# A Perceiver block on Trainium2: the slot stage's tail in another order, with the down product in it tile by tile; activation tables loaded ahead; two of three semaphore clears left out

## The chip, the cores and the metric

The kernel runs on the eight cores of one Trainium2 chip. Each core takes 16 of the 128 batch entries, with all the weights, and the cores exchange nothing. The metric is the device time in microseconds of the slowest core. An engine is called by its name in the text and by its short name in the rows: TensorE (PE, its weight loads PEld), VectorE (DVE), ScalarE (ACT), GpSimd (POOL), SyncE (SP, which only issues transfers here).

## What is computed

Three residual sublayers on x of 32 rows by 256 columns per batch entry; each sees the layer norm of x.

1. Cross attention over 257 context rows, 16 heads, with rotary embedding, low-rank queries and keys and an output projection.
2. Slot attention ("ABC"): 16 heads with 64 slots each. Slot weights come from exp of a clipped projection, divided by their running sum; one running product gives the scores of the slots, their softmax gives the weights, a second running product gives the head's output. That is divided by its root mean square, multiplied by a gated projection and projected back.
3. A mixture of experts, which this change touches most:

```
h      = x @ down_w + down_b                       # 256 -> 128
gate, chosen = softmax / top 2 of (x @ router_w + router_b - cost)
out    = sum over the chosen experts of gate * (gelu(gelu(h) @ w1 + b1) @ w2 + b2)
out   += 0.1 * (gelu(gelu(h) @ shared_w1 + b1) @ shared_w2 + b2)
result = out @ up_w + up_b + gelu(x) @ core_w + core_b
```

All experts are computed for all rows and weighted by a coefficient that is zero for those not chosen. Their hidden widths (128 to 512) make 20 chunks of 128 columns, with the shared one 21.

## The kernel before

A core has 512 rows (16 entries of 32), that is 4 tiles of 128 rows. The kernel is written for each engine by hand: every engine has its own list of instructions, in an order written out in the code, and semaphores make it wait for the others. There is no planner; what stands in an engine's list behind a waiting instruction waits with it. There are four blocks, each a function with its own block of the five lists:

- `make_queries` (q_ in names, L69 on): queries and rotated keys.
- `attend` (a_, L419): 64 units, one for a batch entry and four pairs of heads; `over_units` shifts the parts of a unit against each other as in a pipeline. A unit is: scores on TensorE (L527), row maximum on VectorE (L656), Exp with the row sum on ScalarE (L594), the division (L681), a transpose (L538). In steps 5 and later a piece of the next stage's weights is split into two halves per step (L609, L662, L664); the pieces that belong to Wo are multiplied by `half_norm`, which VectorE computes from norm_w in L648, at the head of its list, after the DMA of norm_w.
- `slot_attention` (s_, L729): 16 units, one for a tile and a group of four heads; unit u is tile u % 4 of group u // 4. `LAST` is 15. The loop of `over_units` runs through the pipeline's full steps, and the rest, the tail, is written out at the end of each engine's list. In the tail the last four units complete the four tiles of x one after the other. The names that the change moves: `project(u)` (TensorE, L959) multiplies a unit's turned heads with Wo; it waits for `added`, the add of the unit before. `add_out(u)` (VectorE, L1275) adds it to x. `moments_of(i)` (VectorE, L1281) takes mean and variance of tile i, `tile_root(i)` (GpSimd, L860) the inverse root, `final_row(i)` (VectorE, L1289) the normed rows, `turn_final(i)` (TensorE, L990) their transpose, `keep_final(i)` (ScalarE, L1179) its copy rows_t and gelu_x, its Gelu. `core_product(i)` (TensorE, L998) multiplies gelu_x with core_w for tiles 0 to 2, `add_core(i)` (VectorE, L1294) adds it to x. `square(u)`, `mean_of(u)`, `root_of(u)`, `scale_heads(u)`, `turn_heads(u)`, `keep_heads(u)`, `low_heads(u)` are the way of a unit's heads from the head product to `project`: sums of squares (ScalarE), mean (VectorE), root (GpSimd), scaling (VectorE), transpose (TensorE), and the split of the result into a high part (ScalarE) and a low part (VectorE). `mix(lo, hi)` (TensorE, L1022) are small products on the weights alone that fill holes.
- `experts` (e_, L1425): TensorE starts with the down product for all 512 rows (L1487), the core product of tile 3 (L1493) and the router's products (L1497). ScalarE makes gelu_h from it and rounds it to gelu_high (L1552, L1554), VectorE makes the rest gelu_low (L1584). A chunk n is then `hide(n)`, three products with the split w1 into a bank of two, Gelu by ScalarE (L1559), and four products with w2 (L1517). TensorE issues `hide(n + 2)` behind the w2 products of chunk n. After chunk 1 ScalarE takes the Exp of the router's logits (L1562), which VectorE uses for a long chain of small operations up to the coefficients; they are needed from chunk 6.

Products whose operands must be exact are split into a high and a low half (`split_product`, L71 to L73, three matmuls each).

Between two blocks stands `semaphores_end()` (L1665): GpSimd clears the semaphores that the block used, and a barrier of all engines follows (L1667, L1668). The block itself ends with a barrier too (lines L83, L428, L738, L1430 in the rows). Activation functions are grouped in table sets; the load of a set (ACT_TABLE_LOAD) is put by the compiler ahead of the activation that needs another one.

## Time and profile before

| | us |
|---|---|
| three runs, median (lowest to highest) | 445.38 (444.88 to 445.86) |
| the profiled execution | 444.76 |
| its span, from first to last instruction, core 7, the slowest | 443.0 |
| the spans of the other cores | 438.3 to 442.5 |

| engine | busy, us | share of the span |
|---|---|---|
| PE | 395.8 | 89% |
| PEld | 294.1 | 66% |
| DVE | 278.3 | 63% |
| ACT | 218.5 | 49% |
| POOL | 150.7 | 34% |

The blocks of core 7 begin at about 0, 97, 204 and 392. The shares are means over four blocks with different limits. A row of the chain of waits or of the timeline has the start in microseconds from the span's start, the duration, the engine, the line of the kernel, what is written and read, how many instructions are merged into it (x4), and in brackets the engine's idle time before it with what ended it. Matmuls are pipelined: their ends are modelled and overlap the next one's start.

### The profile page before, as it was taken

The page shows a single profiled execution, that of the slowest core. Times are in us where ns is not written, and L with a number is a line of the kernel's source. Part 1 is how long each engine was busy: PE and PEld are TensorE (multiplying, and loading weights), DVE is VectorE, ACT ScalarE, POOL GpSimd, SP SyncE. Part 2 cuts the span into 40 slices and gives each one's busy share as a digit, 9 for nine tenths or more (in the row PEclk, how much of TensorE's full clock was granted, in tenths as well). Part 3 has the DMA queues.
Part 4 walks back from the last instruction along what each step waited for, and adds up shares of the span by engine and source line. Part 5 has one row for each costly group of instructions (what it writes and reads, how often), then busy time and mean ns, then how long its engine had stood idle before and what let it go on. Part 6 is the DMA issues. An engine that isn't in the chain of part 4 may idle for free. (4 is left out here: it accounts for less than half of the span.)

```text
span 443.0 us, 11250 instructions; the slowest of 8 cores (438.3 to 443.0 us)
## 1 busy us (share of the span) xinstructions
PE 395.8 (89%) x4389; PEld 294.1 (66%) x4389; DVE 278.3 (63%) x661; ACT 218.5 (49%) x608; POOL 150.7 (34%) x155
## 2 busy tenths in 40 slices
PE   1899899977999988978999999999999989779996
PEld 1554444345666666746777878888888776547984
DVE  3266867657896969652476776777777786615232
ACT  2353343336784847442446565556555564326431
POOL 1077687643000020000364474455455453120000
PEclk9999999985999999999999999999999999969999
DMA  7927100007600000002300050031003000000001
GB/s 192 273 93 249 36 3 1 0 7 234 222 3 1 1 0 3 1 0 80 136 1 4 28 188 3 4 122 55 4 2 127 4 1 4 0 1 1 1 0 47
DMA packets 6311, 23.62 MB, mean 53 GB/s; under 512 B 2175, under 2 KB 3892, under 8 KB 5236
## 3 DMA queue, kind: packets, MB, share of 16 engines
q1 hardware_dynamic: 5972, 22.84, 16.0%
q8 instruction: 35, 0.57, 0.5%
q14 instruction: 16, 0.13, 0.1%
q10 hardware_dynamic: 288, 0.08, 0.1%
HBM read 22.39 MB, written 0.52 MB: 52 GB/s over the span
## 5 line engine op out<-in xcount | busy, mean ns | idle before, releaser
L886 POOL TENSOR_TENSOR group_low<-staging,group_high 128x512 fp32r<-128x512 f32 (+1 forms) x18 | 33.4, 1868 | 36.1 <-ACT group_high L1235 36.1
L538 PE MATMUL a_weight_ps<-ident,a_weights 128*86 128x128 f32 x192 | 28.9, 290 | 5.1 <-DVE a_weights_t L669 5.1
L305 PE MATMUL q_big_ps<-q_q_full,staging 128*96 128x512 f32 x64 | 30.5, 599 | 2.9 <-ACT q_q_full L214 1.5
L391 DVE TENSOR_TENSOR q_straight<-q_big_ps,q_crossed 96x512 f32<-96x512 f32 x32 | 20.5, 679 | 19.5 <-POOL q_crossed L255 19.4
L594 ACT ACTIVATE a_weights<-a_score_ps,a_peak 128x257 f32<-128x257 f32 x64 | 29.5, 468 | 3.3 <-DVE a_peak L656 3.2
L71 PE MATMUL s_vg_ps<-group_low,rows_high 128*128 128x512 f32 x64 | 28.0, 438 | 1.7 <-ACT s_values L1215 1.7
L255 POOL TENSOR_TENSOR q_crossed<-q_crossed,sin_q 96x1024 f32<-96x1024 f32 x10 | 23.6, 2360 | 16.2 <-ACT q_crossed L224 16.2
L1341 DVE RECIPROCAL s_inv_z<-s_s_ps 128x256 f32<-128x256 f32 x16 | 28.0, 1748 | 0.0
L538 PEld LDWEIGHTS a_weight_ps<-ident,a_weights 128*86 128x86 f32 x192 | 20.4, 128 | 11.1 <-issue 9.1
L656 DVE TENSOR_REDUCE a_peak<-a_score_ps 128x2 f32<-128x514 f32 x32 | 21.9, 687 | 6.2 <-PE a_score_ps L527 6.2
L1152 ACT ACTIVATE s_prob<-s_ok 128x256 f32<-128x256 f32 x16 | 6.7, 417 | 38.5 <-DVE s_ok L1306 38.4
L376 DVE TENSOR_TENSOR q_big_ps<-q_big_ps,cos_q 96x1024 f32<-96x1024 f32 x16 | 19.6, 1223 | 9.6 <-ACT q_crossed L224 9.2
L582 ACT ACTIVATE a_weights_t<-a_weight_ps 86x384 f32<-86x384 f32 x32 | 15.6, 487 | 19.8 <-PE a_weight_ps L538 19.7
L73 PE MATMUL s_vg_ps<-group_high,rows_high 128*128 128x512 f32 x64 | 25.4, 396 | 0.0
L1335 DVE SCALAR_TENSOR_TENSOR s_heads<-s_head_ps,s_root,s_gate 128x128 f32<-128x128 f32 x60 | 16.9, 344 | 13.4 <-POOL s_root L858 11.6
L72 PE MATMUL s_vg_ps<-group_high,rows_low 128*128 128x512 f32 x64 | 25.2, 393 | 0.0
L624 POOL TENSOR_TENSOR rstd<-moments,minus_half 128x1 f32<-128x1 f32 x3 | 1.7, 560 | 68.2 <-DVE moments L698 68.2
L553 PE MATMUL a_context_ps<-a_weights_t,keys 86*64 86x256 f32 x192 | 24.2, 387 | 0.7 <-ACT a_weights_t L582 0.7
L1559 ACT ACTIVATE e_hidden<-e_hidden_ps,e_b 128x512 f32<-128x512 f32 x21 | 14.3, 687 | 19.6 <-PE e_hidden_ps L73 19.6
L1517 PEld LDWEIGHTS e_y_ps<-staging,e_hidden 128*128 128x128 f32 x168 | 21.6, 191 | 3.4 <-ACT e_hidden L1559 1.7
L1517 PE MATMUL e_y_ps<-staging,e_hidden 128*128 128x128 f32 x168 | 22.4, 277 | 0.9 <-ACT e_hidden L1559 0.8
L858 POOL TENSOR_TENSOR s_root<-s_mean_sq,minus_half 128x4 f32<-128x4 f32 x16 | 16.2, 1012 | 15.9 <-DVE s_mean_sq L1321 15.8
(276 smaller groups left out, 1145.8 us busy)
## 6 DMA issues: line engine op xcount, KB each, us to landing
staging<-in_slot_w SPq DMA_DIRECT2D x4, 2304.0 KB, 11.6
staging<-in_wq SPq DMA_DIRECT2D x4, 512.0 KB, 7.2
fold_w<-in_xwo_t SPq DMA_DIRECT2D x1, 2048.0 KB, 10.3
staging<-in_ffn_a SPq DMA_DIRECT2D x1, 1856.0 KB, 8.7
staging<-in_wkq SPq DMA_DIRECT2D x4, 384.0 KB, 7.8
staging<-in_ffn_b SPq DMA_DIRECT2D x1, 1344.0 KB, 7.5
staging<-in_ctx SPq DMA_DIRECT2D x2, 576.0 KB, 15.1
fold_w<-in_fold SPq DMA_DIRECT2D x1, 1024.0 KB, 11.7
```

The costliest lines, as they stand in the source:

```text
L71: pe.matmul(out, high, moving_low, start=start, stop=False, **options)
L72: pe.matmul(out, low, moving_high, start=False, stop=False, **options)
L73: return pe.matmul(out, high, moving_high, start=False, stop=stop, **options)
L255: pool.tensor_tensor(crossed[h % 2][:, :, :, :], crossed[h % 2][:, :, :, :], over_batches(rotation["sin_q"][:, :, :]), ALU.mult).then_inc( ...
L305: last = pe.matmul(big_ps[h % 2][0:QC, c, :], wkq_raw[k % 2][:, j, c * QC:(c + 1) * QC], q_full[h % 2][:, :], start=True, stop=True)
L538: last = pe.transpose(weight_ps[0:LN, e, c * P:(c + 1) * P], weights[u % NW][:, e, c * LN:(c + 1) * LN], ident[:, :])
L553: last = pe.matmul(context_ps[e * CD:(e + 1) * CD, 0:NJ * P], keys[:, b, c, :], weights_t[b % 2][:, e, c, :, :].rearrange("p j r -> p (j r ...
L594: last = act.activation(weights[u % NW][:, e, 0:L], score_ps[u % 2][:, e, 0:L], ACT.Exp, bias=peak[:, u % NW, e:e + 1], accum_out=total[:, ...
L656: dve.tensor_reduce(peak[:, u % NW, :], score_ps[u % 2][:, :, 0:L], X, ALU.max, negate=True).then_inc(s["peak_ready"], 1)
L886: pool.tensor_tensor(low, part_of(staging[m % 2], part), high.bitcast(F32), ALU.subtract).then_inc(low_ready[part], 1)
L1341: dve.reciprocal(inv_z[u % 2][:, :], s_ps[:, 256:256 + GM]).then_inc(s["inv_z_ready"], 1)
L1517: last = pe.matmul(y[:, k * FL:(k + 1) * FL], hidden[n % 3][:, k * P:(k + 1) * P], w2[:, n, :], start=opens[n] and k == 0, stop=closes[n], ...
```

## The change

- `attend`: ScalarE begins with an Exp of one column into a spare tile. VectorE's `half_norm` moves from the head of its list into step 5 of the loop; the wait for it comes at the first piece that uses it.
- The semaphore clear and its barrier go behind `make_queries` and behind `slot_attention`; those behind `attend` stay, and clear the semaphores of both blocks so far.
- Slot stage: a Gelu of one column behind the last Exp. The down product is computed per tile in the tail (`down_product`), its Gelu and the rounding on ScalarE (`gelu_down`), the low part on VectorE (`low_down`), and gelu_high and gelu_low are handed to the experts. The final rows have two buffers. The tail's order changes on four engines: `project(14)` and `project(15)` no longer stand behind `turn_final(1)`.
- `experts` begins with `hide(0)` and `hide(1)`; the router's products and the core product of tile 3 follow.

```diff
@@ attend
+            act.activation(to_load[:, :], minus_half[:, 0:1], ACT.Exp)
             act.wait_ge(s["padded"], 1)
...
-            dve.wait_ge(s["norm_loaded"], 16)
-            dve.tensor_scalar(half_norm[:, :], norm_w[:, :], 0.5, None, ALU.mult).then_inc(s["half_norm_ready"], 1)
-            dve.wait_ge(s["half_norm_ready"], 1)
...
+                if t == first_piece_at:
+                    dve.wait_ge(s["norm_loaded"], 16)
+                    dve.tensor_scalar(half_norm[:, :], norm_w[:, :], 0.5, None, ALU.mult).then_inc(s["half_norm_ready"], 1)
@@ slot_attention
+        final = [rows, sb("final", [P, D])]
+        gelu_h = tanh
+        down_w = staging[0][:, FFN_COLUMNS[1]:FFN_COLUMNS[2]].rearrange("p (c n) -> p c n", c=DC)
@@ its tail, gpsimd
             over_z(LAST)
+            root_of(LAST - 1)
             tile_root(0)
-            root_of(LAST - 1)
             root_of(LAST)
@@ its tail, tensor
+            def down_product(i):
+                pe.wait_ge(group_loaded[0], 32)
+                pe.wait_ge(s["rows_t_ready"], i + 1)
+                pe.wait_ge(s["heads_ready"], units)
+                until(pe, s["gelu_h_ready"], i)
+                for c in range(DC):
+                    last = pe.matmul(head_ps[:, i * P:(i + 1) * P], down_w[:, c, :], rows_t[:, c, i * P:(i + 1) * P], start=c == 0, stop=c == DC - 1)
+                last.then_inc(s["h_done"], 1)
...
-            mix(10, 14)
+            mix(10, 13)
             project(LAST - 2)
-            turn_final(0)
-            mix(14, NCH)
             pe.wait_ge(s["prob_t_ready"], units)
             turn_heads(LAST - 1)
-            core_product(0)
+            turn_final(0)
+            mix(13, NCH)
             pe.wait_ge(s["heads_low_ready"], LAST - 1)
             turn_heads(LAST)
+            project(LAST - 1)
+            down_product(0)
+            project(LAST)
             turn_final(1)
-            project(LAST - 1)
+            core_product(0)
+            turn_final(2)
+            down_product(1)
             core_product(1)
-            project(LAST)
-            turn_final(2)
+            turn_final(3)
+            down_product(2)
+            down_product(3)
             core_product(2)
-            turn_final(3)
@@ its tail, scalar
+            def gelu_down(i):
+                mine = slice(i * P, (i + 1) * P)
+                act.wait_ge(s["h_done"], i + 1)
+                act.activation(gelu_h[:, mine], head_ps[:, mine], ACT.Gelu, bias=e_sb["down_b"][:, 0:1]).then_inc(s["gelu_h_ready"], 1)
+                act.wait_ge(s["gelu_h_ready"], i + 1)
+                act.activation(gelu_high[:, mine], gelu_h[:, mine], ACT.Copy).then_inc(s["gelu_high_ready"], 1)
...
             exp_prob(LAST)
+            act.activation(to_load[:, :], minus_half[:, 0:1], ACT.Gelu)
             keep_prob_t(LAST)
+            square(LAST - 1)
             keep_heads(LAST - 2)
-            square(LAST - 1)
             square(LAST)
-            keep_final(0)
             keep_heads(LAST - 1)
             keep_heads(LAST)
-            for i in range(1, NT):
+            for i in range(NT):
                 keep_final(i)
+                gelu_down(i)
@@ its tail, vector: final_row writes final[i % 2] and waits for new_rows_turned i - 1
+            mean_of(LAST - 1)
             moments_of(0)
+            eps_of(LAST)
             low_heads(LAST - 2)
-            mean_of(LAST - 1)
+            scale_heads(LAST - 1)
+            mean_of(LAST)
             final_row(0)
-            eps_of(LAST)
-            mean_of(LAST)
-            scale_heads(LAST - 1)
-            add_out(LAST - 2)
             scale_heads(LAST)
             low_heads(LAST - 1)
+            add_out(LAST - 2)
+            low_heads(LAST)
             moments_of(1)
-            low_heads(LAST)
             final_row(1)
-            add_core(0)
             add_out(LAST - 1)
             moments_of(2)
             final_row(2)
-            add_core(1)
             add_out(LAST)
             moments_of(3)
+            add_core(0)
+            final_row(3)
+            low_down(0)
+            low_down(1)
+            add_core(1)
+            low_down(2)
+            low_down(3)
             add_core(2)
-            final_row(3)
@@ experts, tensor
-            for c in range(DC):
-                last = pe.matmul(h_ps[:, :], down_w[:, c, :], rows_t[:, c, :], start=c == 0, stop=c == DC - 1)
-            last.then_inc(s["h_done"], 1)
+            hide(0)
+            hide(1)
... router's products, then the core product of tile 3
-            pe.wait_ge(s["gelu_high_ready"], 1)
-            pe.wait_ge(s["gelu_low_ready"], 1)
@@ perceiver_block
                 make_queries(...)
-                semaphores_end()
...
-        semaphores_end()
         experts(...)
```

## Rows read from the trace of the kernel before

**Rows 1.** Chain that ended last, core 7: start, duration, engine, tile, line.
```profile
391.92 3.75 PE e_h_ps L1487 x4
395.68 1.71 PE e_out_ps L1493 x4
397.38 1.90 PE e_turn_ps L1497 x16
...
399.62 0.24 PE e_hidden_ps L72
...
401.53 1.26 ACT L1562
...
403.07 1.28 ACT L1559
404.37 0.70 ACT e_hidden L1559
...
405.11 1.16 PE e_y_ps L1517 x8
...
406.96 0.89 PE e_y_ps L1517 x8
```

**Rows 2.** Instructions of the clear, the barrier and the exits: durations, first and last start.
```profile
L1667 POOLq EVENT_SEMAPHORE_RANGE_CLEAR  x3: 222/310/457, 96.2 to 391.1; - x3
L1668 ACTq EVENT_SEMAPHORE  x3: 17/17/17, 96.7 to 391.8; - x3
L83 ACTq EVENT_SEMAPHORE  x1: 17/17/17, 96.0 to 96.0; - x1
L738 ACTq EVENT_SEMAPHORE  x1: 17/17/17, 390.9 to 390.9; - x1
```

**Rows 3.** Timeline of core 7, start of the attention block.
```profile
97.06 0.39 PE L527 MATMUL a_score_ps<-keys_t,queries_low 64*128 64x258 f32 x2 [2.69 <-DVE a_weights L645]
...
98.76 0.15 DVE L648 TENSOR_SCALAR a_half_norm<-a_norm_w 128x1 f32<-128x1 f32 x1 [1.75 <-DMA a_norm_w<-in_norm_w]
98.95 1.29 DVE L656 TENSOR_REDUCE a_peak<-a_score_ps 128x2 f32<-128x514 f32 x2
...
99.72 1.28 ACT L594 ACT_TABLE_LOAD   x1 [4.71 <-DVE a_peak L656]
...
102.09 0.58 PE L527 MATMUL a_score_ps<-keys_t,queries_low 64*128 64x258 f32 x2 [2.53 <-ACT a_weights L594]
```

**Rows 4.** Stretches: length, busy PE, PEld, DVE, ACT, POOL, granted clock; core 7 twice, core 4.
```profile
97.00:113.00 16.00, 13.41 (x102) 10.10 (x102) 10.46 (x28) 9.34 (x31) 6.11 (x8) 0.57 0.62 183
392.00:398.00 6.00, 6.00 (x14) 3.58 (x15) 0.69 (x1) 1.32 (x2) 2.25 (x1) 0.52 0.00 1
...
97.00:113.00 16.00, 12.13 (x116) 9.07 (x116) 12.53 (x34) 11.22 (x38) 5.57 (x8) 0.79 0.88 278
```

**Rows 5.** Timeline: slot block's first product on cores 7 and 4, attention's on core 4.
```profile
204.13 0.36 PE L71 MATMUL s_qk_ps<-rows_low,group_high 128*128 128x256 f32 x1 [1.41 <-PEq L1668]
...
201.04 0.36 PE L71 MATMUL s_qk_ps<-rows_low,group_high 128*128 128x256 f32 x1 [1.41 <-PEq L1668]
...
95.94 0.39 PE L527 MATMUL a_score_ps<-keys_t,queries_low 64*128 64x258 f32 x2 [2.69 <-DVE a_weights L645]
```

**Rows 6.** Timeline of core 7, tail of the slot block.
```profile
370.41 0.38 ACT L1170 ACTIVATE s_prob_t<-s_slot_ps 128x256 f32<-128x256 f32 x1 [2.86 <-PE s_slot_ps L972]
...
375.71 1.48 PE L1030 MATMUL s_s_ps<-staging,e_spread 128*10 128x128 f32 x12
...
381.09 0.40 DVE L1292 TENSOR_SCALAR s_rows<-x_sb,moments,rstd 128x256 f32<-128x256 f32 x1
...
384.04 0.38 PE L71 MATMUL s_out_ps<-group_low,group_high 128*128 128x256 f32 x1
...
390.45 0.25 ACT L1258 ACTIVATE e_mix<-s_s_ps 10x128 f32<-10x128 f32 x1
```

**Rows 7.** Timeline of core 7, the router's last small step before Exp.
```profile
399.77 0.19 DVE L1591 TENSOR_TENSOR e_logits<-e_logits,e_peak 128x32 f32<-128x32 f32 x1
```

55 lines of the change are left out of this document (27 added, 28 removed).

## The prediction

> **What bounds the kernel now.** Four views in this order. First the chain that ended last: it starts only at 391.9, with the first matmul of the experts' block, and is TensorE almost without a break [rows 1]. So there a microsecond that leaves TensorE's stream, or comes forward at its start, is a microsecond of the total. It has one foreign piece: ScalarE changes its tables to Exp and back (401.53 and 403.07) and the third product with w2 waits for it until 405.11 [rows 1]. Second, the ends of the three blocks: all engines are released twice each time, once by the block's own exit and once more by the barrier behind the semaphore clear [rows 2]. Third, the timeline behind the first of these joints: TensorE has little to do until ScalarE's first Exp of the attention is through [rows 3]. Fourth, the granted clock: behind two joints TensorE runs at 1.2 GHz for a while (0.57 of full on the mean of 97 to 113, 0.52 in 392 to 398) and then returns to 2.4 GHz [rows 4]. Everything between these places follows its block's start and is not touched.
>
> The sum is made against the profiled execution: 444.76 us, of which 443.0 are the span of core 7; the median of the runs is 445.38, 0.62 more, and I carry gains over to it unchanged.
>
> **Joint 1, queries to attention.** The exit releases the engines at 96.0, the second barrier at 96.7 [rows 2]: leaving out clear and barrier starts the block 0.75 us earlier. VectorE then waited for the DMA of norm_w before its first row maximum: half_norm ran at 98.76, the maximum at 98.95 [rows 3]. The scores of unit 0 start at 97.06 and are six products of 0.1 us each (an estimate: the first two took 0.39 with their latency), so without this wait the maximum comes at about 97.75: 1.2 us. The wait now stands at step 5, some 20 us on, where the DMA has long landed; if it had not, only that step would stop. Then ScalarE loaded the Exp table after the maximum, 99.72 to 101.00, and only then ran the first Exp [rows 3]; the dummy Exp puts this load at about 96.1 to 97.5, beside the scores and the maximum, ahead of which ScalarE has nothing to do. That is 1.3 us. These three lie one behind the other, since the scores of unit 2 (102.09) wait for the Exp of unit 0: 0.75 + 1.2 + 1.3 = 3.25 us, and after that nothing in the block's start is late except TensorE itself.
>
> What is open is the clock. TensorE stands still for 2.69 us before 97.06 and is at 1.2 GHz soon after; it has another hole of 2.53 before 102.09 [rows 3]. In core 7 0.43 x 2 x 16 = 13.8 us are spent at half rate, in core 4 0.21 x 2 x 16 = 6.7 us [rows 4]. From first score to the next block's first matmul core 7 takes 204.13 - 97.06 = 107.07 us, core 4 201.04 - 95.94 = 105.10 [rows 5]. So 7.1 us less of low clock were worth 2.0 us, 0.28 per us. After the change the hole in front is 0.75 shorter and the one at 100 is gone. If the clock returned at the same moment as before, half of the 3.25 would be lost (work brought forward runs at half rate): 1.6 us. If it returns 3.25 earlier with the work: 3.25. If the low stretch becomes as short as core 4's: 5.2. I take 3.5, near the middle case, because TensorE is now busy without a hole, but all cores count and only one of eight had the short stretch.
>
> **Joint 2** stays, and its clear now covers the semaphores of two blocks. Three clears took 222, 310 and 457 ns, by the number of semaphores in the block [rows 2]. The kept one (222 before, the smallest) becomes as large as the largest or larger, with its drain: it costs 0.2 to 0.5 us, and I take 0.3.
>
> **The slot stage's tail.** I replayed it in the new order, instruction by instruction, with the durations that the same instructions have in the trace. Up to the head product of the last unit nothing moves. The Gelu table load goes behind the last Exp; ScalarE idled 2.86 us there before 370.41 [rows 6], so 1.3 + 0.2 are hidden. Without that cover it would push keep_prob_t of the last unit, and thereby the last head product, by 1.5. keep_heads of unit 13 goes behind four squares, about 1.1 later, and low_heads with it, just to where TensorE comes to ask for it: nothing lost, 0.3 if I am off. Then: before, project(14) stood behind turn_final(1), which waited for the row of 381.09, and project(15) began at 384.04 [rows 6]. Now project(14) runs from about 378.5; project(15) waits only for the add of project(14)'s output, which VectorE does after final_row(1), still at 381.1 + 0.4, so from 381.9. That is 2.1 us earlier. From there to the end of the block was 390.70 - 384.04 = 6.66 before (last ScalarE copy at 390.45 + 0.25) [rows 6], so the old work alone would end at 388.4. Into it come: four down products, each four records of 128 columns at 1.48 / 12 = 0.12 [rows 6], 0.5 us a tile; four pairs of a Gelu and a copy on ScalarE, 0.3 each (an estimate); one wait more per tile, keep_final(i) behind gelu_down(i-1), which waits for down_product(i-1), which on TensorE stands behind turn_final(i). My replay puts rows_t of the last tile at 388.6, its down product at 389.3, the last core product at 390.3 and its add at 390.8; gelu_high is ready at 390.0. So the block ends 0.1 later than before. All the time won goes into the new work: bounds 1.5 earlier and 3 later (a semaphore hop of 0.1 at each of some 15 handovers, and at worst 0.3 us more on each of four tiles).
>
> **Joint 3 and the experts.** The exit released at 390.9, the second barrier at 391.8 [rows 2]: 0.9 us. Then, before: down product 3.75, core product 1.71, router 1.90 [rows 1], two hidden products, two w2 products, two hidden products, and the wait for ScalarE's tables; w2 number 2 starts at 405.11. After: two hidden products at 391.1, three matmuls each; at 2.4 GHz 3 x 0.235 = 0.71, at half rate 1.4 [rows 1]. At half rate: 391.1 + 2.8 + 1.9 (router) + 1.7 (core) = 397.5, then w2 0.89, hidden 0.71, w2 0.89, hidden 0.71 = 400.7. ScalarE: router's result 395.8, three VectorE steps of about 0.2 (the third ran at 399.77 with 0.19, and the router's product ended at 397.38 + 1.90 = 399.3) [rows 1, 7] to 396.4, then 1.28 + 0.23 + 1.28 = 399.2, Gelu of hidden 2 by 399.9: before 400.7, so the change of tables is hidden now. Gain 405.11 - 400.7 = 4.4. All at 2.4 GHz: 391.1 + 1.4 + 1.9 + 1.1 (core, an estimate: the 1.71 were mostly at half rate) + 3.2 = 398.7, gain 6.4, and ScalarE is then just in time (398.5). The clock was at half from 391 until 397.4 [rows 4]. I take 4.8: half rate during the hidden products, full from about the core product on. It holds joint 3 and the tail's 0.1. Later the kernel is TensorE again, and the coefficients come 5 us earlier, as the chain does.
>
> Sum: 3.5 - 0.3 + 4.8 = 8.0 us; 444.76 - 8.0 = 436.8, and for the median 445.38 - 8.0 = 437.4.
>
> **A rule beside the rows.** The load at 403.07 takes 1.28 and so ends at 404.35, and the next activation begins at 404.37: a switch costs 1.28 and nothing else on ScalarE [rows 1]. The Trainium skill (ScalarE: Activation LUTs, What ACT_TABLE_LOAD costs) puts a drain of about 1380 ns on top of 1283 ns for each switch to another set. By that, the two loads that leave the path here would be worth 1.4 us more each, and the sum would be some 10.8 instead of 8.0; I go by the rows, which show no such gap.
>
> **Rivals.**
> (a) The clock is kind: the low stretch of the attention is core 4's, and TensorE does not fall before the experts. 5.2 - 0.3 + 6.4 = 11.3: 434.1. For it: the tail now has down products where TensorE stood idle. Against: all eight cores fell at both joints. 0.2.
> (b) The tail is late by 2 to 3 us through the new handovers per tile, each of which crosses TensorE, ScalarE and back. 3.5 - 0.3 + 4.8 - 2.5 = 5.5: 439.9. Nothing in the trace shows the new order, so this is the least certain step. 0.2.
> (c) Squares are not served by the tables of Gelu, so that square(14) loads the old tables again and the first Gelu loads Gelu's: 2 x 1.3 us in the middle of the tail, 8.0 - 2.6: 440.0. The trace has squares only with Exp's tables loaded; but it has Copy and Tanh under both. The Trainium skill (ScalarE: Activation LUTs, Table sets: the hidden batching unit) names relu, copy, identity and abs as the cheap functions that every set carries, which leaves Square open. 0.03.
> (d) The other side: TensorE falls to 1.2 GHz within the tail, at the wait for the last two units' heads, and stays there through tile-by-tile work that is too thin until well into the experts. Lost is at most half of each such microsecond. To be slower than before it must eat 8 us, 16 us more of low clock on TensorE's path: from about 378 to 400, after which the experts' products are dense. Just at that point it is 445.5; with the attention's gain at its lower end 447. 0.04.
>
> **Numbers.** Forecast 437.4 with 0.53, its own range 436 to 439. The range of 8 in 10 runs from (a) to beyond (b) and (c): 434.2 to 440.8. Faster by over 0.2% (0.9 us, about what a measurement of this kernel can tell from no change): everything but (d) and a tail worse than thought twice over: 0.93. Within: 0.03. Slower: 0.04.
>
> **What would show it.** Each step right: in joint 1 no idle of TensorE over 0.5 us between the first scores and the third unit's, the Exp load before 97.5 counted from a block start at 96.0; one L1667 clear of 0.4 us or more; the tail's last activation within 1 us of 390.7 less the 3.2 won before; the first hidden product 0.3 us after it; both table loads of the experts beside TensorE at work, and w2 number 2 about 9.6 us after the block's start instead of 13.2. Wrong: TensorE idle before each turn_final(i) or down_product(i) adding up to 2 us or more in the tail; a fourth or fifth table load; a clock still at half 10 us into the attention or 6 us into the experts.

## The result, and the profile after

The changed kernel takes 435.46 us (435.07 to 436.01, four runs) against 445.13 of the kernel before on the same chip: ratio 0.9782, 95% interval 0.9764 to 0.9799. That is 9.7 us, where 8.0 were forecast. The profiled execution took 435.60, its slowest core, number 3, has a span of 433.3; core 7, which the rows of before show, has 433.1.

First the chain of waits of the kernel after, core 3 (start, duration, engine, tile, line). It answers to [rows 1].

```profile
388.32 0.47 PE e_hidden_ps L71
...
389.94 1.68 PE e_turn_ps L1530 x16
391.62 0.97 PE e_out_ps L1535 x4
392.58 0.89 PE e_y_ps L1545 x8
...
394.18 0.89 PE e_y_ps L1545 x8
...
395.75 0.89 PE e_y_ps L1545 x8
```

It begins as before with the first product of the experts' block, 3.6 us earlier than on core 7 of [rows 1], and is TensorE alone: ScalarE's two table loads are gone from it. The core product takes 0.97 where it took 1.71, the third w2 product starts at 395.75 instead of 405.11.

The same place in the timeline of the kernel after, core 7; the bracket has the engine's idle time before the row and what ended it.

```profile
387.04 0.25 ACT L1285 ACTIVATE e_mix<-s_s_ps 10x128 f32<-10x128 f32 x1
388.11 0.47 PE L71 MATMUL e_hidden_ps<-gelu_low,w_high 128*128 128x512 f32 x1 [0.86 <-PEq L741]
...
389.56 1.84 PE L1530 MATMUL e_turn_ps<-e_router_w,rows_t 128*128 128x8 f32 x16
390.46 1.28 ACT L1586 ACT_TABLE_LOAD   x1
391.26 1.11 PE L1535 MATMUL e_out_ps<-staging,gelu_x 128*128 128x256 f32 x4
392.11 0.23 ACT L1586 ACTIVATE e_prob<-e_logits 128x32 f32<-128x32 f32 x1 [0.37 <-DVE e_logits L1612]
...
392.36 1.28 ACT L1583 ACT_TABLE_LOAD   x1
...
395.38 0.83 PE L1545 MATMUL e_y_ps<-staging,e_hidden 128*128 128x128 f32 x6
```

TensorE is idle 0.86 us at joint 3. The first load lies wholly beside the router's and the core product, and there is no gap ahead of 395.38. In the kernel before the idle stretch was 2.25 us, core 7:

```profile
391.92 1.19 PE L1487 MATMUL e_h_ps<-rows_t,staging 128*128 128x512 f32 x1 [2.25 <-PEq L1668]
```

The tail of the slot stage, same core; it answers to [rows 6].

```profile
376.87 0.60 PE L1022 MATMUL s_head_ps<-rows_t,staging 128*128 128x128 f32 x4
...
379.13 0.36 PE L71 MATMUL s_out_ps<-group_low,group_high 128*128 128x256 f32 x1 [1.66 <-DVE x_sb L1306]
...
385.70 0.68 PE L1022 MATMUL s_head_ps<-rows_t,staging 128*128 128x128 f32 x4 [1.12 <-ACT rows_t L1201]
386.22 1.03 PE L1013 MATMUL s_pair_ps<-staging,gelu_x 128*128 128x256 f32 x4
```

And the opening of attention, same core; it answers to [rows 3].

```profile
95.44 1.28 ACT L571 ACT_TABLE_LOAD   x1 [1.01 <-PEq L83]
...
95.71 0.48 PE L527 MATMUL a_score_ps<-keys_t,queries_low 64*128 64x258 f32 x2 [1.93 <-DVE a_weights L647]
...
96.66 1.33 DVE L654 TENSOR_REDUCE a_peak<-a_score_ps 128x2 f32<-128x514 f32 x2 [1.01 <-PE a_score_ps L527]
96.73 0.20 ACT L571 ACTIVATE a_to_load<-minus_half 128x1 f32<-128x1 f32 x1
...
97.45 0.48 ACT L596 ACTIVATE a_weights<-a_score_ps,a_peak 128x257 f32<-128x257 f32 x1 [0.52 <-DVE a_peak L654]
...
98.53 0.58 PE L527 MATMUL a_score_ps<-keys_t,queries_low 64*128 64x258 f32 x2 [0.20 <-ACT a_weights L596]
```

From the first scores to those of unit 2 it is 2.82 us, against 102.09 - 97.06 = 5.03 in [rows 3], and TensorE is idle 0.20 us ahead of them instead of 2.53. On the cores whose clock was still up there (0 and 4) this gap is 0.83 and 0.78 us: at 2.4 GHz TensorE is through with the products ahead of it sooner.

Last the clock, in stretches of the kernel after, core 7 (length, busy PE, PEld, DVE, ACT, POOL, granted clock, DMA); it answers to [rows 4].

```profile
97.00:113.00 16.00, 15.61 (x130) 11.46 (x128) 13.34 (x35) 10.88 (x39) 4.95 (x7) 0.72 0.75 232
386.00:392.00 6.00, 5.14 (x34) 4.40 (x33) 1.12 (x5) 3.53 (x7) 2.38 (x1) 1.00 0.02 4
```

At joint 1 TensorE still falls to 1.2 GHz. At joint 3 it stays at 2.4 GHz on all eight cores; before, all eight fell.

**How to measure the parts.** The time is that of the slowest core, and which core is slow varies from run to run. The mean of the eight cores' spans is steadier: for the kernel before it was 441.15, 441.17 and 441.16 us on three chips, while its slowest core on those chips averaged 445.7, 443.8 and 444.0. So parts are given as mean spans, with the time beside it where it matters. The kernel before has 441.2; the kernel after, in a run of its own, 432.0 (431.7 to 432.2 over four executions). In some executions (up to four of seven of one kernel) the cores of one die, or of both, were slowed as a whole at a lower clock; they are left out everywhere.

Each number in the next table is the mean over the eight cores of one profiled execution, worked out from TensorE's timeline. "Attention" runs from the first scores to the slot stage's first product, joint 2 included; "slots" from there to the last slot matmul; "joint 3" from there to the first w2 product; "rest" from there to the end of the span.

| kernel | first scores at | attention | slots | joint 3 | rest |
|---|---|---|---|---|---|
| before | 96.24 | 106.62 | 185.27 | 10.76 | 42.17 |
| after (first run) | 95.85 | 105.09 | 185.41 | 4.96 | 40.92 |
| after (own run) | 95.93 | 105.22 | 185.11 | 4.97 | 40.86 |
| after, third clear back | 95.36 | 105.63 | 185.14 | 5.92 | 41.07 |
| before, no third clear | 96.73 | 106.72 | 185.29 | 9.03 | 42.14 |
| before, attention part alone | 95.69 | 105.37 | 185.27 | 10.14 | 42.09 |
| after, down product in experts | 95.41 | 104.93 | 183.19 | 6.86 | 42.06 |
| after, no clear at joints | 95.68 | 103.66 | 184.95 | 4.96 | 40.84 |
| that with filled opening | 95.59 | 102.09 | 185.10 | 4.97 | 40.87 |

So the 9 us lie in three places: 0.4 ahead of the first scores and 1.5 in attention, 5.8 at joint 3, 1.3 in the experts' rest. The 0.4 is the least sure: with the same code up to that point, the first scores stood anywhere from 95.36 to 95.93.

### The profile page after: what moved, and what is told of

Same layout as the page of the kernel before. It is cut to its first block and busy times, and to the rows that moved or that the text cites. A ratio compares the mean times of both kernels' runs of the same rounds, so it can differ in the third digit from the quotient of the medians.

```text
span 433.3 us, 11264 instructions; the slowest of 8 cores (430.9 to 433.3 us)
## 1 busy us (share of the span) xinstructions
PE 391.3 (90%) x4401; PEld 293.5 (68%) x4401; DVE 279.6 (65%) x664; ACT 219.5 (51%) x616; POOL 150.7 (35%) x155
## 5 line engine op out<-in xcount | busy, mean ns | idle before, releaser
L684 DVE TENSOR_SCALAR a_weights<-a_weights,a_inverse 128x257 f32<-128x257 f32 x64 | 22.1, 387 | 1.1
## 6 DMA issues: line engine op xcount, KB each, us to landing
staging<-in_slot_w SPq DMA_DIRECT2D x4, 2304.0 KB, 10.8
```

The lines of the kernel that those rows point to most:

```text
L684: last = dve.tensor_scalar(weights[u % NW][:, e, 0:L], weights[u % NW][:, e, 0:L], inverse[:, u % NW, e:e + 1], None, ALU.mult)
```

## Experiments at joint 3

**The third clear put back into the kernel after.** Two theories for the clock that no longer falls at joint 3: the shorter idle stretch (T1), or what TensorE does on both sides (T2).

```diff
+        semaphores_end()
         experts(nc, sem, stored, out, x_sb, rows_t, ...)
```

> The changed kernel with the clear and barrier of joint 3 (slot attention to experts) put back, and nothing else. The changed kernel took 435.5 us, 9.7 us under the kernel before, and no core's granted clock fell to 1.2 GHz at joint 3. Theory T1: the clock stays up because TensorE's idle stretch at joint 3 is 0.86 us instead of 2.25; with the clear back the stretch is about 1.8 us, the clock falls again within some microseconds of the joint on most cores, and the kernel costs 0.93 us for the clear plus about 2 us for some 6 us of experts at half rate: 438.4 us (437.8 to 439.0). Rival T2: the clock stays up because of what TensorE does on both sides of the joint (down products in the tail, first hidden products straight after it); the granted clock stays at 1.00 from 370 us on, and only the clear itself is paid: 436.4 us (436.0 to 436.8).

Measured: 437.1 us, mean span 433.4. The time lies between the two ranges; the clock decides, for T2: the idle stretch doubled and the clock stayed up on all eight cores. Its core 7, the first hidden product and the stretch behind it:

```profile
389.34 0.47 PE L71 MATMUL e_hidden_ps<-gelu_low,w_high 128*128 128x512 f32 x1 [1.81 <-PEq L1689]
...
389.30:397.30 8.00, 7.96 (x55) 7.37 (x55) 3.76 (x19) 5.33 (x7) 2.38 (x1) 1.00 0.01 3
```

Joint 3 became 5.92 - 4.97 = 0.95 us longer: that is the clear and its barrier, and nothing else. (The mean span is 1.4 up; attention, where the clock of single cores varies, see below, has 0.4 to 0.5 of that.)

**The third clear alone out of the kernel before.**

```diff
-        semaphores_end()
         experts(nc, sem, stored, out, x_sb, rows_t, ...)
```

> The kernel before with the clear and barrier of joint 3 alone left out; tail and experts otherwise as before, so the whole down product, its Gelu, the copy of its high half and the low half still open the experts. T1: the idle stretch at the joint shrinks from 2.25 to about 1.3 us and the clock stays at 2.4 GHz over the joint, gain 0.93 + about 2 = 3 us, 442.1 us. T2: the later idle stretches of the experts' opening are still there and the clock falls as before, gain 0.93 us alone, 444.2 us (443.9 to 444.5).

Measured: 442.8 us, mean span 439.3, 1.8 under the kernel before. Between the two times expected: joint 3 is 1.73 shorter, 0.95 by the clear and 0.8 by shorter slow stretches (3.4 us on all eight cores, where six of eight had 6.7 in the kernel before). But the clock still falls, with an idle stretch of 1.32 us, shorter than the 1.81 that did no harm in the run above. Core 7, first expert product and the stretch behind it:

```profile
390.21 3.26 PE L1487 MATMUL e_h_ps<-rows_t,staging 128*128 128x512 f32 x4 [1.32 <-PEq L738]
...
390.20:398.00 7.80, 7.70 (x31) 5.07 (x31) 1.26 (x4) 2.07 (x4) 2.34 (x1) 0.78 0.02 3
```

So T1 does not explain the clock by itself. Counted over the last 7.9 us ahead of the first expert product, the two kernels are about as busy (4.56 us of TensorE here, 4.72 with the clear put back, 5.54 in the kernel after, 3.64 in the kernel before); what differs is the tail, its order and the down products in it, and what opens the experts.

**The new tail, but the down product whole in the experts.** PE list, the other engines likewise:

```diff
@@ slot_attention, tail, tensor
-            down_product(0)
...
-            down_product(1)
...
-            down_product(2)
-            down_product(3)
@@ experts, tensor
-            hide(0)
-            hide(1)
+            for c in range(DC):
+                last = pe.matmul(h_ps[:, :], down_w[:, c, :], rows_t[:, c, :], start=c == 0, stop=c == DC - 1)
+            last.then_inc(s["h_done"], 1)
 (router's products, core product of tile 3)
+            pe.wait_ge(s["gelu_high_ready"], 1)
+            pe.wait_ge(s["gelu_low_ready"], 1)
+            hide(0)
+            hide(1)
```

> The changed kernel with the down product, its Gelu, the copy of its high half and its low half back at the head of the experts, whole; the new order of the tail, the second row buffer, both table loads and the clears as in the changed kernel. It parts the reordering from the moved product. If the tail's gain is the order's (project(15) no longer behind turn_final), the tail without the four down products is 1 to 1.5 us shorter than the changed kernel's 18.8 from the last head product to the block's end, and the experts cost what they cost in the kernel before without its third clear (9.0 from the slot stage's last matmul to the first w2 product, then 42.1, against 4.96 and 40.9): 5.3 less 1.2, mean span 436.0. Rival: the tail's length is not TensorE's and the down products lay in its gaps: the tail is as long, mean span 437.3. And if the denser tail holds the clock by itself (TensorE idle less before the joint), the experts keep 2.4 GHz in this run too and it is 435.

Measured: mean span 432.5, time 436.0 (435.6 to 437.0): only 0.5 (spans) to 1.2 us (sum of the table's last three columns) behind the kernel after. All three times expected were too high, even the lowest, which had the right reason: that the tail holds the clock by itself. The slot part is 1.9 to 2.2 us shorter, as expected. But joint 3 costs 6.86, not the 9.0 of the run before, because the clock stays up here as well:

```profile
381.24 1.95 PE L1518 MATMUL e_h_ps<-rows_t,staging 128*128 128x512 f32 x4 [0.78 <-PEq L741]
...
387.96 1.28 ACT L1587 ACT_TABLE_LOAD   x1
...
389.50 1.28 ACT L1584 ACT_TABLE_LOAD   x1
...
391.53 1.16 PE L1542 MATMUL e_y_ps<-staging,e_hidden 128*128 128x128 f32 x8 [0.77 <-ACT e_hidden L1584]
```

The down product takes 1.95 at 2.4 GHz; it took 3.26 in the run before and 3.75 in [rows 1]. The wait for ScalarE's tables is back (0.77), which is most of the 1.2 us that "rest" is longer. So the order of the tail (the second row buffer and `project(14)`, `project(15)` no longer behind `turn_final`) carries most of the gain at joint 3; moving the down product adds 0.5 to 1.2. Here TensorE is idle for 0.78 us at the joint and not 1.32 as in the run before; the new order with the down product in the experts and a longer idle stretch was not tried. Three of the eight cores fell inside the tail here, behind TensorE's wait of 2.1 us for `project(15)` (0.84 to 0.87 over 380 to 388, back at 2.4 GHz before the joint), as two had in the kernel before (0.82 and 0.92 there); with the down products in the tail none did.

**When the clock fell.** T2 names the work on both sides of the joint. The traces of the kernels with the old tail leave only the side ahead of it. Core 7 of the kernel before, its last two slot products on TensorE, then the stretch around the last of them and the one just ahead of the experts' first product at 391.92:

```profile
387.30 1.10 PE L1007 MATMUL s_pair_ps<-staging,gelu_x 128*128 128x256 f32 x4 [0.97 <-issue]
389.24 0.44 PE L995 MATMUL s_pair_ps<-ident,s_rows 128*128 128x128 f32 x2 [0.84 <-DVE s_rows L1292]
...
389.60:390.80 1.20, 0.07 (x1) 0.00 (x0) 0.00 (x0) 0.95 (x3) 0.00 (x0) 1.00 0.00 0
390.95:391.90 0.95, 0.00 (x0) 0.01 (x1) 0.00 (x0) 0.00 (x0) 0.00 (x0) 0.50 0.00 0
```

The clock was down before the experts began. So it was on all eight cores, by 0.4 to 1.5 us, and by 0.2 to 1.3 us in the run with the attention part alone (below), which has the old tail too. In the run without the third clear it fell 0.02 to 0.34 us ahead of the first expert product on five cores, and 0.3 to 0.7 us behind it on three. What opens the experts cannot have brought about a fall that came before it. Ahead of the joint the old tail has idle stretches of 0.97 and 0.84 us with 1.1 us of work between them and 0.44 behind; the new one has a single stretch of 1.12 (385.70 above) with 1.5 us of work behind it.

Not settled: which feature of the old tail makes the clock fall. It is neither the length of the last idle stretch alone (first two runs) nor what stands behind the joint.

## Experiments in attention

**The attention part alone, on the kernel before**: first clear and barrier out, Exp's table ahead, `half_norm` in step 5.

```diff
@@ perceiver_block, behind make_queries
-                semaphores_end()
@@ attend, scalar, first
+            act.activation(to_load[:, :], minus_half[:, 0:1], ACT.Exp)
@@ attend, vector
-            dve.wait_ge(s["norm_loaded"], 16)        # and half_norm: to step 5
```

> The kernel before with only the attention part of the change: first clear and barrier out, Exp's table loaded ahead, wait for norm_w moved to the first piece. By the prediction's sum: joint 1 1.0 us, attention 3.5, joint 2's larger clear -0.3: 4.2 us faster, 440.9 us. By the trace of the changed kernel (first score to the first matmul after joint 2 is 1.5 us shorter on the mean of the cores, 2.0 on core 7, joint 2's 0.38 included, and 0.75 for the clear beside it): 2.3 to 2.8 us faster, 442.5 us; and if the time that attention gives back to its own longer slow-clock stretch is larger still, 1.5 us faster. The granted clock at joint 1 falls to 0.5 in all cases.

Measured: 442.6 us, mean span 438.95, 2.2 under the kernel before. The time ratio, 0.9891 (0.9843 to 0.9938), would say 4.9 us, but on this chip the kernel before had, in six of seven executions, one core with a span of 445.9 to 446.6 where the mean was 441.2 (median time 447.98), so I go by the mean: it is next to the 2.3 to 2.8 estimated from the kernel after's trace, and the prediction's 3.5 - 0.3 did not hold. The 4.2 of the expectation counts the barrier of joint 1 twice, since the 3.5 contains it. (In the execution of the table 0.6 of its 2.5 lie at joint 3, where the clock varied too.)

**Each of the two undone alone, in the kernel after.** First the Exp of one column:

```diff
-            act.activation(to_load[:, :], minus_half[:, 0:1], ACT.Exp)
```

> The changed kernel without the first of its two table loads: no dummy Exp at the head of attention, so ScalarE loads Exp's tables behind the first row maximum. Prediction's term: 1.3 us on every core, mean span 433.3 against 432.0 of the changed kernel. Rival: part of it comes back, since the cores fell to 1.2 GHz either way and the slow stretch covers less work when TensorE stands idle in it: 0.5 to 0.9 us, mean span 432.5 to 432.9.

Then VectorE's wait and scaling back at the head of its list:

```diff
+            dve.wait_ge(s["norm_loaded"], 16)
+            dve.tensor_scalar(half_norm[:, :], norm_w[:, :], 0.5, None, ALU.mult).then_inc(s["half_norm_ready"], 1)
+            dve.wait_ge(s["half_norm_ready"], 1)
             def step(t, at):
...
-                if t == first_piece_at:
-                    (the same wait and scaling)
```

> The changed kernel with VectorE's wait for norm_w and its scaling back at the head of attention. Prediction's term: 1.2 us, mean span 433.2. In the changed kernel the first maximum runs 1.0 us after the block's first score and norm_w's DMA is issued at 95.44, with 1.7 us from issue to the product in the kernel before, so the maximum would start 0.9 to 1.2 us later. Rival: with Exp's load already beside it the wait is partly hidden (the load itself ends only at 96.7 us): 0.6 to 0.8 us, mean span 432.7.

Measured, against 432.0 and 435.6 of the kernel after: without the preload mean span 432.2 and time 437.2; with norm_w first mean span 432.5 and time 437.8. So on the mean core the preload is worth 0.2 and the moved wait 0.5, on the slowest 1.6 and 2.2. All the gains expected were higher, though the 0.6 to 0.8 of the second rival nearly held. The 0.2 cannot be told from nothing: mean spans of single executions lie 431.3 to 432.2 in the kernel after and 431.8 to 433.1 without the preload, and the intervals of the two time ratios overlap. Two cores of the run without the preload, number 0 and number 1 (load, scores of unit 2, first product of the slot stage, then the clock over 96 to 112), show where the gain goes:

```profile
96.65 1.28 ACT L594 ACT_TABLE_LOAD   x1 [2.73 <-DVE a_peak L652]
99.02 0.58 PE L527 MATMUL a_score_ps<-keys_t,queries_low 64*128 64x258 f32 x2 [1.76 <-ACT a_weights L594]
199.47 0.35 PE L71 MATMUL s_qk_ps<-rows_low,group_high 128*128 128x256 f32 x1 [1.78 <-PEq L1687]
96.00:112.00 16.00, 13.87 (x128) 10.27 (x126) 13.26 (x34) 11.97 (x39) 5.88 (x8) 0.79 0.80 247
...
97.27 1.28 ACT L594 ACT_TABLE_LOAD   x1 [3.02 <-DVE a_peak L652]
99.64 0.58 PE L527 MATMUL a_score_ps<-keys_t,queries_low 64*128 64x258 f32 x2 [1.48 <-ACT a_weights L594]
202.39 0.36 PE L71 MATMUL s_qk_ps<-rows_low,group_high 128*128 128x256 f32 x1 [1.78 <-PEq L1687]
96.00:112.00 16.00, 14.52 (x113) 10.85 (x110) 10.58 (x27) 9.75 (x32) 6.25 (x9) 0.58 0.76 241
```

From the scores of unit 2 on, the first needs 199.47 - 99.02 = 100.45 us and the second 102.75. Their slow stretches are 0.21 x 2 x 16 = 6.7 and 0.42 x 2 x 16 = 13.4 us. So on these two cores the load behind the maximum costs its 1 us in the opening (3.8 to 4.1 us from first scores to unit 2 instead of 2.8), but on some cores a shorter slow stretch gives it back, and on others a longer one adds to it. In the kernel after all eight cores lie between 104.6 and 106.6 for attention, here between 104.2 and 106.8, with norm_w first between 104.4 and 107.2.

**A filler at joint 1.** Can the clock be held?

```diff
@@ make_queries, tensor, at the end
             over_heads(step)
+            for _ in range(3):
+                pe.matmul(big_ps[1][0:QC, 0, :], wkq_raw[1][:, 0, 0:QC], q_full[1][:, :], start=True, stop=True)
```

> The changed kernel with three matmuls added (96x512, result read by nobody) at the end of the query stage's TensorE list, where TensorE is idle from 93.8 us to the stage's end at 95.2; they wait for nothing and lie beside ScalarE's and VectorE's last copies. In the changed kernel the granted clock fell to 0.5 at 96 us and came back at about 106 on core 7, some 10 us. If it falls because TensorE stands idle for 1.9 us at this joint, then with 0.5 us of idle it stays at 1.00 there and attention's first 10 us run at full rate: TensorE is busy over 90% of them and bound by its clock in part, worth by the 2.5 us that 13.8 us of half rate were priced at about 1.5 to 2.8 us, 433.0 us. Rival: attention's opening itself (waits for the peak and the exponent between products) lets the clock fall whatever is before it: no gain, 435.5 us, or 435.8 if the last filler delays the stage's end.

Measured: 436.7 us, mean span 431.8: no gain, partly for a reason of its own. Core 3:

```profile
92.95 2.81 PE L344 MATMUL q_big_ps<-q_q_full,staging 128*96 128x512 f32 x6
...
96.31 0.39 PE L529 MATMUL a_score_ps<-keys_t,queries_low 64*128 64x258 f32 x2 [0.54 <-DVE a_weights L649]
...
96.00:112.00 16.00, 12.82 (x138) 9.48 (x140) 13.69 (x39) 12.17 (x41) 6.35 (x8) 1.00 0.70 217
```

Each matmul is two records of 0.47 us, so the three take 2.81 and hold the stage back by 1 us. Against that, three of eight cores never fell, the other five fell at about 100 instead of 96, and five of the eight (the three, and two that were slow for only 3.4 us) ran attention in 103.05 to 103.09 us instead of 105.1.

**A shorter filler**, one of 512 and one of 128 columns (against the run before):

```diff
-            for _ in range(3):
-                pe.matmul(big_ps[1][0:QC, 0, :], ..., q_full[1][:, :], ...)
+            for columns in (512, 128):
+                pe.matmul(big_ps[1][0:QC, 0, 0:columns], ..., q_full[1][:, 0:columns], ...)
```

> The changed kernel with a shorter filler than the three matmuls tried before: those took 2.81 us and held the query stage's end 1.45 us back, while the cores whose clock stayed up ran from the first scores to the first matmul after joint 2 in 103.05 us instead of 104.6 to 105.1. This one is a matmul of 512 columns and one of 128 (0.94 + about 0.25 us), which end at the stage's own end and hold nothing back. Theory: the clock is held by TensorE having work in the stretch, so the filler brings the first scores back to where the changed kernel has them and keeps the gain behind: mean span 430.0 to 430.8 us, 1.1 to 1.8 under the changed kernel. Rival: with 0.8 us of idle at the joint the clock falls at once as without a filler, mean span 431.8.

Beside it ran the kernel after itself:

> The changed kernel itself once more, as the measure for the three runs beside it. Mean span over the eight cores 431.8 us (431.5 to 432.2), as in its first four runs; time 435.1 to 436.5.

Measured: filler 435.7 us, mean span 432.3; kernel after 435.6, 432.0. Nothing gained. The idle stretch at the joint is 0.69 us and holds nothing back, but the clock falls all the same, only later: 3.2 to 4.7 us behind the first scores, where in the kernel after beside it seven cores fell within 1.3. Over 96 to 100 it was 0.79 to 1.00 by core, instead of 0.50 to 0.74, and over 100 to 104 it was 0.50 to 0.85. So neither theory was right: it does not fall at once, and the idle stretch is not all that makes it fall. What is left, argued and not yet shown here, are the gaps of the opening itself.

Why nothing was gained although six of the eight slow stretches were shorter (6.7 us instead of 10.2): what a slow stretch costs depends on when it begins. In the profiles of these two runs, the first filler's and the kernel after's first, attention took

| slow stretch, us | begins behind the first scores, us | attention, us | cores |
|---|---|---|---|
| none or 3.4 | - or 2.6 | 103.05 to 103.09 | 5 |
| 6.7 | 3.3 to 4.7 | 104.5 to 105.1 | 7 |
| 10.2 | 0.1 to 1.3 | 104.6 to 105.1 | 13 |
| 10.2 | 2.9 to 3.3 | 105.8 to 106.0 | 5 |
| 13.5 | about 0 | 106.6 | 2 |

With the clock up throughout (core 1 with the first filler), TensorE was busy for 1.60 of the 3 us from 96 on, and for 2.81 of the 3 us from 108 on: early it has time to spare, and a low clock costs less. So a short late stretch cost as much as a long early one.

**No clear at any joint.** GpSimd clears the semaphores of the finished stage while the others work in the next, and no barrier follows.

```diff
@@ attend, gpsimd, behind its rotations
+            nc.clear_and_free_semaphores(of_before)    # those of make_queries
@@ slot_attention, gpsimd, first
+            nc.clear_and_free_semaphores(of_before)    # those of attend
@@ perceiver_block
-            semaphores_end()
```

> The changed kernel with the last clear and its barrier at joint 2 gone too: GpSimd clears the query stage's semaphores in the middle of attention, and attention's at the head of the slot stage, beside the other engines' work, and no barrier follows. In the changed kernel this clear is 507 ns, its drain 188, and TensorE's wait for the barrier ended 1.79 us after its last work, of which the block's own exit took about 0.5. Theory: 1.1 to 1.3 us off the path on every core, mean span 430.6 us. Rival: GpSimd's rotations in attention or its first root in the slot stage come late by the clear's 0.5 us and someone waits for them: under 0.5 us gained.

Measured: 434.5 us, mean span 430.9, 1.1 under the kernel after, as expected. TensorE's idle stretch at joint 2 goes from the 1.79 us of the kernel after to 0.79.

**All together**: the short filler, one of 256 columns at the end of attention, and no clears.

> The short filler at joint 1, one matmul of 256 columns (0.47 us) as a filler at the end of attention, where TensorE is idle while VectorE adds the last output, and no clear at joint 2 as in the run before this: the version meant to beat both kernels. If the parts add up: 1.1 to 1.8 from the clock at joint 1, 1.2 from the clear, and up to 0.3 on the mean where the clock fell at joint 2 (two of eight cores in the changed kernel's profile): mean span 428.6 to 429.5 us, time 432 to 433 us. If the parts get in each other's way (the clock falls later instead, as it did at 100 us on five of eight cores with the long filler), 430.5 us.

Measured: 434.1 us, mean span 430.8, the second case of the expectation. That is the run before and nothing more; the fillers at the joints added nothing. The clock fell on all eight cores again, 3.5 to 4.3 us behind the first scores.

**The opening's own gaps filled**, on the version without clears and with the short filler:

```diff
@@ attend, tensor
+            def fill(n):
+                for _ in range(n):
+                    pe.matmul(context_ps[:, 0:256], ident[:, :], omap[:, 0, :], start=True, stop=True)
             def step(t, at):
+                if t == 1:
+                    fill(2)
...
                     until(pe, s["keys_low_ready"], b + 1 - TURNED)
+                    if u == 2:
+                        fill(2)
                     until(pe, s["weighed"], u - 1)
```

> The version without any clear at the joints (mean span 430.9, time 434.5), plus the short filler at the end of the query stage and four matmuls of 256 columns (0.47 us each at 2.4 GHz) in the gaps of attention's opening: two while TensorE waits for the first exponent (idle 0.95 us before the third unit's scores), two ahead of the keys' transposes at step 1 (idle 0.88). The short filler alone put the fall to 1.2 GHz off by 2 to 5 us and won nothing, so the fall comes from the opening's own gaps. Theory: with the gaps filled the clock stays at 1.00 through attention on most cores; the cores that kept it with the long filler needed 103.05 us from the first scores to joint 2's end against 105.1, so 1.5 to 2 us: mean span 429.1 (428.8 to 429.6), time 432.5, the fastest of all versions. Rival: the fall needs less than these gaps (the later ones of 0.2 to 0.4 us do), or comes behind the filled stretch all the same; then the fillers, at 0.94 us each at 1.2 GHz, cost 0.5 to 1.5 us: mean span 431.4 to 432.4.

Measured: 432.1 us (431.9 to 432.1, three executions), ratio to the kernel before 0.9685 (0.9624 to 0.9746), mean span 428.7, just under the lowest expected: the fastest of all, 3.4 us under the kernel after and 13 under the kernel before. The clock stayed up on all eight cores; the two pairs of fillers in the opening are what this run has and the one before it has not, apart from the filler at the end of attention. Which of the two pairs does it was not tried, nor whether the short filler is needed. Core 6, opening, slot stage's first product, and the stretch:

```profile
98.15 1.13 PE L511 MATMUL a_context_ps<-omap,ident 128*128 128x256 f32 x4
99.21 0.39 PE L537 MATMUL a_score_ps<-keys_t,queries_low 64*128 64x258 f32 x2
...
101.63 1.03 PE L511 MATMUL a_context_ps<-omap,ident 128*128 128x256 f32 x4
...
198.76 0.36 PE L71 MATMUL s_qk_ps<-rows_low,group_high 128*128 128x256 f32 x1 [0.78 <-PEq L430]
...
96.00:112.00 16.00, 14.30 (x142) 10.61 (x144) 13.44 (x39) 11.79 (x40) 6.38 (x8) 1.00 0.63 191
```

Attention takes 102.06 to 102.12 on all eight cores; without the fillers it was 102.1 on the one core with the shortest slow stretch and 103.7 on the mean. So the scatter between cores in attention is the clock's, not the work's.

## Why the prediction came out right in the sum, step by step

The forecast was 8.0 us of gain and the gain is 9.7 (9.2 to 9.4 by the mean of the spans); the time of 435.46 is inside the range, though below the likeliest case's own 436 to 439. Two of the three terms were off, in opposite directions: attention by 1.2 too much, the experts with the tail by 2.2 too little. That the sum came out no further off than that is partly luck.

- **Joint 1's barrier, 0.75.** As read: the first scores stood 1.06 us behind the block's exit [rows 2, 3] and stand 0.3 behind it now (95.4 and 95.71).
- **The opening, 1.2 + 1.3.** On core 7 the way from the first scores to those of unit 2 is 5.03 - 2.82 = 2.21 us shorter, with the load where it was forecast. That step held within 0.3: the first maximum starts 0.95 us behind the first scores (96.66), where the sum had 0.69.
- **What the clock leaves of it, the choice of 3.5.** This is the first step that failed. On core 7 alone it fits: 204.13 - 97.06 [rows 5] became 200.36 - 95.71, that is 2.42 less, and 2.8 without joint 2's larger clear, to which 0.75 comes. But core 4 gained nothing, 105.10 before [rows 5] and 105.10 after: its slow stretch had been 6.7 us and is now 10.2 (0.68 over 97 to 113). On the mean of eight it is 1.5 in attention and 0.4 ahead of it, where 3.2 net were forecast; the attention part run alone gave 2.2. With joint 2's 0.38 added back that is 2.3 in all, and the bound of 1.6 for a clock that returns when it did was nearer than the 3.5 chosen. The prediction's own sign of being wrong here, "a clock still at half 10 us into the attention", came on all eight cores: the clock returned 10.3 to 13.6 us behind the first scores.
- **Joint 2, -0.3.** The clear took 507 ns and TensorE's wait went from 1.41 [rows 5] to 1.79: -0.38.
- **The tail, 0.1 later.** Near: TensorE's last slot product is where it was (185.27 before, 185.1 to 185.4 after), and the block's exit, which the forecast was about, came 0.2 earlier on core 7, counted from the last head product (388.00 - 369.16 = 18.84 against 390.89 - 371.89 = 19.00), and 0.3 to 0.6 earlier on the mean, counted from the slot stage's first product. (In the working, 381.9 + 6.66 is 388.6 and not 388.4; nothing further was built on it.) `project(15)` was placed 10.0 us behind the last head product and came 9.97 behind it (369.16 to 379.13); the Gelu load ran at 364.84, hidden. The down products cost 1.9 to 2.2 of the tail, which is what the reordering won.
- **Joint 3's barrier, 0.9.** 0.95 with everything else equal.
- **The experts, 4.8 with the tail's 0.1.** The second step that failed, and the larger one. "Half rate during the hidden products, full from about the core product on" did not come: the clock never fell. The working for 2.4 GHz throughout gave 6.4; measured were 5.8 at the joint and 1.3 behind it, 7.0 with the tail. Of the 0.6 between 6.4 and 7.0, core 7 shows 0.3 in the router's and the core product (1.9 + 1.1 in the sum, 1.70 + 0.95 measured at 2.4 GHz, 389.56 to 392.20) and 0.3 in the earlier exit. The router's Exp came sooner than the sum had it, since its table load was issued ahead of the wait for the logits (390.46, logits at 392.1), but in neither working did TensorE wait for it.
- **The rule on table loads.** The Trainium skill (ScalarE: Activation LUTs, What ACT_TABLE_LOAD costs) would have made each switch 1.4 us dearer, in all 10.8 with the two loads that the prediction counted; three left the path, attention's and the experts' two. The traces do not agree with it: in the rows of after the load of 95.44 takes 1.28 and the activation behind it starts at 96.73, 0.01 us later; the gap of 0.37 behind the load of 390.46 is a wait for VectorE. The gain of 9.7 lies between 8.0 and 10.8 by chance, since the larger part of the miss is the clock.
- **Rivals.** (a) was right in its half on the experts and wrong in its half on attention. Against it stood "all eight cores fell at both joints"; at joint 3 that was a fact about the old order, not about the joint. (b), (c) and (d) did not happen: the handovers per tile did not make the tail longer than reckoned, squares ran under Gelu's tables without a load, and no core fell in the tail. But (d) was real nearby: with the new order and without the down products three of eight cores did fall there.

## What to carry to other kernels

Where the clock falls at a joint, first see when it fell: here it was down before the next stage began, so the stage to change was the one ahead. Do not go by the barrier's idle stretch alone: 1.8 us did no harm behind the new tail, 1.3 did behind the old one, and 0.7 ahead of attention's thin opening did not save the clock. Price a gain in such a stretch on every core, not on the slowest, since they fall for different lengths. And four matmuls that nobody reads, in two gaps of attention's opening, were worth 1.6 us of attention on the mean core, about as much as the earlier table load and the moved wait together (1.5, with joint 2's larger clear taken off).

## What the runs showed of the hardware

- A stretch at 1.2 GHz had 3.4, 6.7, 10 or 13.5 us on different cores, with the same instructions; within one execution of the run without the preload, 6.7 to 13.4. Against cores with the clock up throughout (103.05), 10.2 us of it cost attention 1.6 to 2.0 us when it began within 1.3 us of the first scores, and 2.8 to 3.0 us when it began about 3 us behind them; 3.4 us of it cost nothing that shows.
- At joint 3 the granted clock fell while TensorE stood idle, 0.4 to 1.5 us before its next product, on all eight cores of the kernel before; with the new tail and an idle stretch of 1.81 us it fell on none.
- A clear of semaphores took longer the more it covered: 222 ns for attention's 36, 310 for the query stage's 51, 507 for both together. With its barrier and the release of the engines the cost on TensorE was 0.95 us at joint 3. Done beside other work it cost nothing that the spans show.
- ScalarE's table load can be issued ahead of the wait of the activation that needs it (390.46), and was in another place issued behind it (96.65, after 2.73 us of waiting for the row maximum). What decides it was not tried.
- An fp32 matmul of 512 columns is two records of 0.47 us each, so the first filler was twice as long as meant.
